# Two graph attention layers on one core: context products one double step later, tanh and relu moved out of ScalarE's steps, half of the transposed probabilities copied by VectorE

## Chip, cores and metric

The kernel runs on one core of a Trainium2 chip. The metric is the device time in microseconds (us) of one execution. Engines in the text: TensorE (PE for matmuls, PEld for weight loads), VectorE (DVE), ScalarE (ACT), GpSimd (POOL) and SyncE (SP), which only issues the DMAs.

## The reference, cut to what matters

32 graphs of 256 nodes with 384 features pass through two layers, each with layer norm, relu and a residual. Layer 0 is masked softmax attention with 6 heads of 64; layer 1 is a graph attention with 12 heads of 32, a gate and an ELU.

```python
h = relu(layernorm(x))
q, k, v = h @ Wq + bq, h @ Wk + bk, h @ Wv + bv            # 6 heads of 64
p = softmax(q @ k.T / 8 + where(adj, 0, -9e15))            # per head, 256 x 256
x = x + (p @ v) @ Wf + bf
h = relu(layernorm(x))
g = h @ W1                                                 # 12 heads of 32
th = tanh(g)
a = leaky_relu(th @ w_src + (th @ w_dst).T, 0.2)           # 256 x 256 per head
f = elu(softmax(where(adj, a, -999)) @ g + b)
gate = sigmoid(h @ H_w.T + H_b)
x = x + gate * f + (1 - gate) * h
```

## The kernel before

Two graphs form a pair (512 nodes, four tiles of 128 rows), and 16 pairs pass through a software pipeline. One body of the loop works for up to four pairs at once: pair pn (load and first layer norm), p0 (layer 0), p1 (layer 1 up to its attention) and p2 (the rest of layer 1). Every engine has its own body (`tensor_body`, `vector_body`, `scalar_body`, `gpsimd_body`, `sync_body`) with its instructions in an order written out by hand; nothing reorders them, and an instruction that waits holds all that stand behind it on its engine. Engines are tied by semaphores, one `Signal` per kind of event, counted per pair.

A body has two stages. The 11 slots hold the Q, K and V projections of p0 (one each slot) with the second half of the attention of p2 (`s_rows`, `neighbours`, `gather`), its ELU and its mix with the gate. Then come 15 steps (`STEPS`, 0 to 14): layer 0's attention of p0 with layer 1's preparation and first attention groups of p1. Behind the steps TensorE does the output products of layer 0 (`output`).

Layer 0's attention takes two steps for each two heads (a double step, i = 0 to 5; its two heads are units 2i and 2i + 1). At the even step 2i: `scores(i)` on TensorE (mask product L413, q k products L421), row maxima on VectorE (L730), exp with row sums on ScalarE (L897). At the odd step 2i + 1: reciprocals (L738) and the normalising multiplies, half on VectorE (L741) and half on ScalarE (L886). At step 2i + 2: `probs_T` on TensorE (L435), then ScalarE copies both transposed units from PSUM to `probsT` (L918). At step 2i + 3: `context(i)` on TensorE (L452), which waits for both copies. After two contexts the bank `ctx` is complete: `context_high` (ScalarE, L826) and `context_low` (VectorE, L662) take it out at steps 6, 10 and 14 (`CONTEXT`); the first context of the next chunk waits for `context_low`.

Four PSUM banks serve the scores and the transposed probabilities in turn. `scores(i + 1)` writes the two banks in which `probs_T(i - 1)` stood, so it waits, by `reader_done`, until both copies of these units are done. `probs` and `probsT` hold four units each, that is two double steps.

Work of p1 in the same steps, in each engine's order: h products at steps 0 and 1 and gate products at 3, 5, 7, 9 on TensorE; tanh of h (L907), the copy of h (L910), the relu of the normalised rows (L952, steps 0 and 1, behind the exps) and the gate's tanh (L882, one step behind the gate product, ahead of the exps) on ScalarE; the products with w_src and w_dst on GpSimd (L1042, L1043) and their sums on VectorE (L745). Step 3 makes dmax (L748) and the split of s (`s_parts`), step 4 transposes dmax on TensorE (`dT`, L510, ahead of `scores(2)` in its queue), takes its maximum and spreads it by a product (`top`), and VectorE makes `e_in` (L760 to L766), ScalarE `e_out` and `e_leak` (L921 to L923). At steps 5, 7, 9, 11 (`FACTORS`) a tile of G is made from h and these factors (L775, L777, L778 on VectorE, L1027 on GpSimd), and split into three bf16 parts X (L933, L792, L927, L1033). From step 9 on the groups of layer 1's attention run: `s_rows` (L368), `neighbours` (L604, writes Mp), `gather` (L389, L399). `acc_leave` and `divide` (L623 to L637) take the sums out. At step 12 GpSimd adds hr and y (L1020). At step 13 ScalarE normalises the next pair into `hn` (L946).

Of the kernel before, what the change touches and what calls it, by code (L numbers as in the profile page):

```python
# [33 lines left out]
P = 128  # L34
# [22 lines left out]
HY_STEP = 12  # L57
HEADS2 = UNITS // 2
CONTEXT = (6, 10, 14)
# [3 lines left out]
EXP_SLOTS, ELU_SLOTS, MIX_SLOT = ((4, 8), (4, 9), 6)  # L63
# [90 lines left out]
def graph_layers(nc, x, adj, adjT, Wq, Wk, Wv, Wf, W1, HwT, bq, bk, bv, bf, gb, w_src, w_dst, Hb, out):  # L154
# [53 lines left out]
    e_in, e_out = sb("e_in", [P, T, 3, AH]), sb("e_out", [P, T, 3, AH])  # L208
    e_leak = sb("e_leak", [P, T, AH])
# [36 lines left out]
    pt_done, pv_done = sig("pt_done", UNITS), sig("pv_done", HEADS2)  # L246
# [5 lines left out]
    th_done, h1_done, gl_done, gate_done = sig("th_done", T), sig("h1_done", T), sig("gl_done", T), sig("gate_done", T)  # L252
# [107 lines left out]
    def tensor_body(pe, p0, p1, p2):  # L360
# [144 lines left out]
        for s in range(STEPS):  # L505
# [37 lines left out]
            if p0 is not None and s % 2 == 1 and 0 <= s - 3 < UNITS:  # L543
                context((s - 3) // 2)
# [34 lines left out]
    def vector_body(dve, pn, p0, p1, p2):  # L579
# [138 lines left out]
        for s in range(STEPS):  # L718
# [7 lines left out]
            if p0 is not None and s % 2 == 0 and s < UNITS:  # L726
                for n in (s, s + 1):
# [3 lines left out]
                                            AX.X, ALU.max, negate=True).then_inc(max_done.sem, 1)  # L731
            if p0 is not None and s in CONTEXT:
# [37 lines left out]
            if p1 is not None and s in FACTORS:  # L770
# [6 lines left out]
                nc.vector.tensor_copy(G[:, t % 2, 0, :, OD:E1], e_out[:, t, 2, :].unsqueeze(2))  # L777
                nc.vector.tensor_copy(G[:, t % 2, 1, :, OD:E1], e_leak[:, t, :].unsqueeze(2)).then_inc(g1_done.sem, 1)  # L778
# [39 lines left out]
    def scalar_body(act, pn, p0, p1, p2):  # L818
# [14 lines left out]
        for slot in range(SLOTS + 1):  # L833
            if p2 is not None and slot in EXP_SLOTS:
# [42 lines left out]
        for s in range(STEPS):  # L877
            if p0 is not None and s in CONTEXT:
                context_high(CONTEXT.index(s))
            for t in at(GATE_STEPS, s - 1) if p1 is not None else ():  # L880
                act.wait_ge(gl_done.sem, gl_done.upto(p1, t + 1))
                nc.scalar.activation(gl[:, t, :], gl[:, t, :], ACT.Tanh, scale=0.5).then_inc(gate_done.sem, 1)  # L882
# [28 lines left out]
            for n in (s - 2, s - 1) if p0 is not None and s % 2 == 0 and 0 < s // 2 <= HEADS2 else ():  # L911
# [6 lines left out]
                nc.scalar.activation(probsT[:, n % 4, :, :].rearrange("p k q -> p (k q)"), o[:, :], ACT.Copy).then_inc(pt_done.sem, 1)  # L918
            if p1 is not None and s == PREPARE + 1:
# [3 lines left out]
                nc.scalar.activation(e_leak[:, :, :], e_in[:, :, 2, :], ACT.Exp, scale=LEAK, bias=shift_c[:, :]).then_inc(e_done.sem, 1)  # L923
# [15 lines left out]
            if pn is not None and s == NORM:  # L939
# [15 lines left out]
    def gpsimd_body(pool, pn, p0, p1, p2):  # L955
# [57 lines left out]
        for s in range(STEPS):  # L1013
            if p1 is not None and s == HY_STEP:
# [6 lines left out]
            if p1 is not None and s in LEAK_STEPS:  # L1021
# [158 lines left out]
```

## Time and profile before

| | us |
|---|---|
| median of 3 runs (1622.8 to 1630.54) | 1626.31 |
| profiled execution, its own time | 1620.8 |
| its span, first to last instruction | 1619.0 |
| TensorE busy | 1355.2 |
| VectorE busy | 1241.5 |
| ScalarE busy | 910.2 |
| GpSimd busy | 724.1 |

Times in a timeline are microseconds from the span's start. Matmuls overlap each other in the records, so TensorE's busy time is not the same as work at full rate. "idle before <-releaser" is the time in which the engine had nothing to run and the instruction whose end let it go on.

### The profile page before, as it was taken

How to read it: one execution, taken by the hardware profiler on the slowest of the kernel's cores; microseconds unless marked ns; L12 is line 12 of the kernel's file. 1: busy time of each engine (PE TensorE's matmuls, PEld its weight loads, DVE VectorE, ACT ScalarE, POOL GpSimd, SP SyncE). 2: the span in 40 equal slices, each digit the busy share in tenths (PEclk: the TensorE clock that was granted, in tenths of full speed). 3: DMA queues.
4: the chain of work that ended last, by engine and by line, in shares of the span. 5: the costliest groups of instructions: out<-in, count | busy, mean ns of one | idle time of the engine just before them, and what ended most of it. 6: DMA issues, size and time to landing. Idle time of an engine off the chain costs nothing.

```text
span 1619.0 us, 35012 instructions
## 1 busy us (share of the span) xinstructions
PE 1355.2 (84%) x11920; PEld 1091.1 (67%) x11920; DVE 1241.5 (77%) x3048; ACT 910.2 (56%) x2183; POOL 724.1 (45%) x799
## 2 busy tenths in 40 slices
PE   5697988889798898979889897988979898897664
PEld 4385857767586776857677685766758576685554
DVE  4338878878887887878788787878778787777876
ACT  4557474665737466483746738365574736657230
POOL 4024444545444363545446344543634445353453
PEclk9899999999999999999999999999999999999876
DMA  5000000101000010100001010000101001000000
GB/s 156 1 27 1 27 20 2 47 1 45 0 23 23 0 45 0 38 7 23 23 0 45 0 32 13 15 31 0 45 0 32 13 0 45 0 23 0 10 11 20
DMA packets 37646, 34.28 MB, mean 21 GB/s; under 512 B 18401, under 2 KB 37601, under 8 KB 37601
## 3 DMA queue, kind: packets, MB, share of 16 engines
q1 hardware_dynamic: 37600, 33.71, 6.8%
q8 instruction: 24, 0.39, 0.1%
q14 instruction: 22, 0.17, 0.0%
HBM read 21.12 MB, written 12.58 MB: 21 GB/s over the span
## 4 chain that ended last, share of the span: by engine, by line
issue 33%; POOL 22%; PE 19%; ACT 13%; DVE 11%; DMA 1%; POOLq 1%; SPq 0%; ACTq 0%; DVEq 0%
ACT probs L897 6%; PE bank L452 4%; ACT probsT L918 4%; PE bank L421 4%; DVE Mp L604 3%; POOL part L965 3%; POOL xb L1000 3%; POOL hy L1020 3%; POOL h L994 2%; POOL h L971 2%; POOL G L1043 2%; POOL G L1042 2%; PE bank L348 2%; PE bank L413 2%; DVE nmax L730 2%
## 5 line engine op out<-in xcount | busy, mean ns | idle before, releaser
L604 DVE SCALAR_TENSOR_TENSOR Mp<-bank,d_neg,adj_n 128x256 bf16<-128x256 f32 x768 | 317.8, 478 | 54.2 <-PE bank L368 52.9
L897 ACT ACTIVATE probs<-bank,nmax 128x256 f32<-128x256 f32 x384 | 177.1, 475 | 126.6 <-DVE nmax L730 126.6
L1033 POOL TENSOR_TENSOR X<-G,X 128x792 bf16<-128x792 f32 x64 | 109.6, 1712 | 261.9 <-ACT X L927 261.8
L452 PE MATMUL bank<-probsT,v_sb 128*64 128x256 f32 x768 | 117.4, 431 | 113.6 <-ACT probsT L918 113.6
L399 PE MATMUL bank<-X,Mp 128*128 128x66 bf16 x4608 | 185.7, 200 | 2.0 <-DVE Mp L604 2.0
L399 PEld LDWEIGHTS bank<-X,Mp 128*128 128x128 bf16 x4608 | 177.5, 102 | 9.3 <-issue 3.9
L730 DVE TENSOR_REDUCE nmax<-bank 128x2 f32<-128x512 f32 x192 | 123.1, 682 | 69.5 <-PE bank L421 68.5
L452 PEld LDWEIGHTS bank<-probsT,v_sb 128*64 128x64 f32 x768 | 52.1, 148 | 151.1 <-ACT probsT L918 115.3
L965 POOL TENSOR_TENSOR part<-part 128x198 f32<-128x198 f32 x128 | 75.6, 614 | 157.5 <-DVE part L625 157.5
L368 PE MATMUL bank<-sT,sel 128*128 128x256 bf16 x384 | 77.2, 284 | 58.6 <-DVE Mp L604 56.9
L1027 POOL TENSOR_TENSOR G<-h,e_leak 128x384 f32<-128x384 f32 x64 | 58.2, 919 | 141.8 <-ACT e_leak L923 136.4
L421 PE MATMUL bank<-kT,qT 64*128 64x256 f32 x768 | 117.3, 427 | 0.0
L971 POOL TENSOR_TENSOR h<-h,gb_b 128x384 f32<-128x384 f32 x64 | 69.8, 1109 | 98.0 <-DVE h L637 98.0
L861 ACT ACTIVATE qT<-bank,bq_c 128x512 f32<-128x512 f32 x48 | 33.0, 688 | 142.8 <-PE bank L350 142.8
L435 PE MATMUL bank<-ident,probs 128*128 128x128 f32 x768 | 109.3, 287 | 2.0 <-ACT probs L886 2.0
L994 POOL TENSOR_TENSOR h<-h,hr 128x384 f32<-128x384 f32 x64 | 71.2, 1132 | 86.5 <-DVE h L644 86.5
L435 PEld LDWEIGHTS bank<-ident,probs 128*128 128x128 f32 x768 | 87.7, 147 | 27.0 <-issue 24.1
L918 ACT ACTIVATE probsT<-bank 128x512 f32<-128x512 f32 x192 | 104.9, 610 | 1.0 <-PE bank L435 1.0
L421 PEld LDWEIGHTS bank<-kT,qT 64*128 64x128 f32 x768 | 70.8, 199 | 50.5 <-issue 45.1
L389 PE MATMUL bank<-X,adj_p 128*128 128x198 bf16 x768 | 80.8, 257 | 18.7 <-DVE part L625 18.7
L368 PEld LDWEIGHTS bank<-sT,sel 128*128 128x128 bf16 x384 | 23.9, 99 | 105.7 <-DVE Mp L604 69.9
L348 PE MATMUL bank<-W_hi,hT_hi 128*128 128x384 f32 x192 | 70.5, 367 | 28.4 <-ACT h L910 19.2
(149 smaller groups left out, 3938.6 us busy)
## 6 DMA issues: line engine op xcount, KB each, us to landing
x_sb<-in_x SPq DMA_DIRECT2D x16, 768.0 KB, 4.7
out<-hy SPq DMA_DIRECT2D x32, 384.0 KB, 2.4
adj_u<-in_adj SPq DMA_DIRECT2D x16, 128.0 KB, 4.4
adjT_u<-in_adjT SPq DMA_DIRECT2D x16, 128.0 KB, 2.4
y<-in_Wq SPq DMA_DIRECT2D x1, 576.0 KB, 6.0
hr<-in_Wk SPq DMA_DIRECT2D x1, 576.0 KB, 8.9
hy<-in_Wv SPq DMA_DIRECT2D x1, 576.0 KB, 9.1
gl<-in_Wf SPq DMA_DIRECT2D x1, 576.0 KB, 10.0
```

The source lines that it names most:

```text
L348: nc.tensor.matmul(o, stat_hi, mov_hi, start=c == 0, stop=False, skip_group_check=True)
L399: last = nc.tensor.matmul(o, Mp[:, n % 2, k, j, seg(i)], X[:, 2 * g + j, part, :, head + k, :], start=False, stop=False, skip_group_check= ...
L421: last = nc.tensor.matmul(o[side][:, q * NODES:(q + 1) * NODES], qT[rows, c, seg(2 * g + q)], kT[rows, c, g * NODES:(g + 1) * NODES], star ...
L435: last = nc.tensor.transpose(o[:, k * NODES + q * P:k * NODES + (q + 1) * P], probs[:, n % 4, q, seg(k)], ident[:, :])
L452: last = nc.tensor.matmul(ctx[side * HD:(side + 1) * HD, g * NODES:(g + 1) * NODES], v_sb[:, 2 * g + k, head * HD:(head + 1) * HD], probsT ...
L604: last = nc.vector.scalar_tensor_tensor(Mp[:, n % 2, k, j, :], o[:, k * NODES:(k + 1) * NODES], d_neg[:, t, head + k:head + k + 1], adj_n[ ...
L730: nc.vector.tensor_reduce(nmax[:, n % 4, :], o[:, :].rearrange("p (q k) -> p q k", q=2), AX.X, ALU.max, negate=True).then_inc(max_done.sem, 1)
L897: nc.scalar.activation(probs[:, n % 4, q, :], o[:, q * NODES:(q + 1) * NODES], ACT.Exp, bias=nmax[:, n % 4, q:q + 1], accum_out=rsum[:, n ...
L918: nc.scalar.activation(probsT[:, n % 4, :, :].rearrange("p k q -> p (k q)"), o[:, :], ACT.Copy).then_inc(pt_done.sem, 1)
L965: nc.gpsimd.tensor_tensor(part1[:, i, :, :].rearrange(flat), part1[:, i, :, :].rearrange(flat), part2[:, i, :, :].rearrange(flat), ALU.add ...
L994: nc.gpsimd.tensor_tensor(v, v, hr[:, t, :], ALU.subtract).then_inc(w1_done.sem, 1)
L1033: nc.gpsimd.tensor_tensor(X[:, t, 2, :, :, :].rearrange(f3), G[:, t % 2, :, :, :].rearrange(f3), X[:, t, 1, :, :, :].rearrange(f3), ALU.su ...
```

## The change

- Contexts come at steps 5, 7, 9, 11, 13 and 14 (`PV_STEPS`) instead of 3, 5, ..., 13. `context_high` and `context_low` come at steps 8 and 12, and the third behind the loop.
- VectorE copies each odd unit's transposed probabilities, behind the row maxima of the same even step; ScalarE copies the even unit's. `pt_done` becomes `pt0_done` and `pt1_done`.
- The gate's tanh runs in slots 1 and 2 of the next body, two tiles in one instruction, instead of in the steps.
- The relu of the normalised rows (hr) goes from ScalarE to GpSimd, at step 4. ScalarE waits for it before it writes `hn` at step 13.
- `e_leak` becomes the fourth part of `e_out`, and the two small copies into G become one maximum of `e_out` with itself over both parts.

```diff
-CONTEXT = (6, 10, 14)
+PV_STEPS = (5, 7, 9, 11, 13, 14)
+CONTEXT = (8, 12, STEPS)
+HR_STEP, HY_STEP = (4, 12)
+GATE_SLOTS = (1, 2)
 # context(i), TensorE
-            pe.wait_ge(pt_done.sem, pt_done.upto(p0, 2 * i + 2))
+            pe.wait_ge(pt0_done.sem, pt0_done.upto(p0, i + 1))
+            pe.wait_ge(pt1_done.sem, pt1_done.upto(p0, i + 1))
...
-            if p0 is not None and s % 2 == 1 and 0 <= s - 3 < UNITS:
-                context((s - 3) // 2)
+            if p0 is not None and s in PV_STEPS:
+                context(PV_STEPS.index(s))
 # VectorE, behind the row maxima of step s
+            for n in (s - 1,) if p0 is not None and s % 2 == 0 and 0 < s // 2 <= HEADS2 else ():
+                dve.wait_ge(use0.sem, use0.upto(p0, filled("PT", n)))
...
+                nc.vector.tensor_copy(probsT[:, n % 4, :, :].rearrange("p k q -> p (k q)"), o[:, :]).then_inc(pt1_done.sem, 1)
...
-                nc.vector.tensor_copy(G[:, t % 2, 0, :, OD:E1], e_out[:, t, 2, :].unsqueeze(2))
-                nc.vector.tensor_copy(G[:, t % 2, 1, :, OD:E1], e_leak[:, t, :].unsqueeze(2)).then_inc(g1_done.sem, 1)
+                nc.vector.tensor_tensor(G[:, t % 2, :, :, OD], e_out[:, t, 2:4, :], e_out[:, t, 2:4, :],
+                                        ALU.max).then_inc(g1_done.sem, 1)
...
+        if p0 is not None:
+            context_low(KC - 1)
 # ScalarE
+            if p2 is not None and slot in GATE_SLOTS:
+                t = 2 * GATE_SLOTS.index(slot)
+                act.wait_ge(gl_done.sem, gl_done.upto(p2, t + 2))
+                nc.scalar.activation(gl[:, t:t + 2, :], gl[:, t:t + 2, :], ACT.Tanh, scale=0.5).then_inc(gate_done.sem, 1)
...
-            for t in at(GATE_STEPS, s - 1) if p1 is not None else ():
-                act.wait_ge(gl_done.sem, gl_done.upto(p1, t + 1))
-                nc.scalar.activation(gl[:, t, :], gl[:, t, :], ACT.Tanh, scale=0.5).then_inc(gate_done.sem, 1)
...
-            for n in (s - 2, s - 1) if p0 is not None and s % 2 == 0 and 0 < s // 2 <= HEADS2 else ():
+            for n in (s - 2,) if p0 is not None and s % 2 == 0 and 0 < s // 2 <= HEADS2 else ():
...
+                if p1 is not None:
+                    act.wait_ge(hr_done.sem, hr_done.upto(p1, T))
...
-            if p1 is not None and s < 2:
-                if s == 0:
-                    act.wait_ge(ln2_done.sem, ln2_done.upto(p1, T))
-                for t in (2 * s, 2 * s + 1):
-                    nc.scalar.activation(hr[:, t, :], hn[:, t, :], ACT.Relu).then_inc(hr_done.sem, 1)
+        if p0 is not None:
+            context_high(KC - 1)
 # GpSimd
+            if p1 is not None and s == HR_STEP:
+                pool.wait_ge(ln2_done.sem, ln2_done.upto(p1, T))
+                settle(pool)
+                for t in range(T):
+                    nc.gpsimd.tensor_scalar(hr[:, t, :], hn[:, t, :], 0.0, None, ALU.max).then_inc(hr_done.sem, 1)
```

## Rows read from the trace of the kernel before

**Rows 1.** The page, busy time of each engine with its share of the span.
```profile
PE 1355.2 (84%) x11920; PEld 1091.1 (67%) x11920; DVE 1241.5 (77%) x3048; ACT 910.2 (56%) x2183; POOL 724.1 (45%) x799
```

**Rows 2.** Waits, whole span: who waited for whom, us, times, longest.
```profile
PE bank L452 <- ACT probsT L918: 113.6, 81, 2.7
```

**Rows 3.** Waits of TensorE between 700 and 796 us.
```profile
PE bank L452 <- ACT probsT L918: 7.0, 5, 2.3
```

**Rows 4.** Busy time by stretch: steps 4 to 14, and the projections.
```profile
699.00:737.50 38.50, 31.53 (x313) 23.10 (x311) 31.31 (x79) 29.16 (x73) 15.40 (x14) 0.96 0.00 0
...
745.00:775.70 30.70, 29.97 (x294) 25.95 (x293) 26.66 (x73) 15.07 (x28) 15.58 (x19) 1.00 0.13 43
```

**Rows 5.** Timeline of TensorE: start, duration, instruction, idle before and releaser.
```profile
705.63 0.61 PE L413 MATMUL bank<-mask,ident_b 128*128 128x512 bf16 x2
...
712.05 1.08 PE L452 MATMUL bank<-probsT,v_sb 128*64 128x256 f32 x8 [1.82 <-ACT probsT L918]
713.06 0.61 PE L413 MATMUL bank<-mask,ident_b 128*128 128x512 bf16 x2
...
792.36 1.97 PE L452 MATMUL bank<-probsT,v_sb 128*64 128x256 f32 x8 [2.32 <-ACT probsT L918]
794.26 0.47 PE L510 MATMUL bank<-ident,dmax 128*128 128x128 f32 x1
```

**Rows 6.** By stretch as rows 4, behind two like waits; PEclk third from last.
```profile
792.40:794.30 1.90, 1.90 (x9) 0.76 (x10) 1.76 (x8) 0.70 (x2) 0.00 (x0) 0.50 0.00 0
...
889.20:891.00 1.80, 1.76 (x13) 0.80 (x13) 1.66 (x8) 0.78 (x2) 0.00 (x0) 1.00 0.00 0
```

**Rows 7.** Timeline of VectorE.
```profile
707.68 1.27 DVE L730 TENSOR_REDUCE nmax<-bank 128x2 f32<-128x512 f32 x2
...
714.76 1.29 DVE L730 TENSOR_REDUCE nmax<-bank 128x2 f32<-128x512 f32 x2 [1.80 <-PE bank L421]
...
731.05 1.66 DVE L604 SCALAR_TENSOR_TENSOR Mp<-bank,d_neg,adj_n 128x256 bf16<-128x256 f32 x4 [0.66 <-PE bank L368]
...
734.60 1.65 DVE L604 SCALAR_TENSOR_TENSOR Mp<-bank,d_neg,adj_n 128x256 bf16<-128x256 f32 x4
737.57 0.75 DVE L662 SCALAR_TENSOR_TENSOR cT_lo<-bank,bv_c,cT_hi 128x512 fp32r<-128x512 f32 x1 [1.32 <-ACT cT_hi L826]
...
783.54 1.37 DVE L741 TENSOR_SCALAR probs<-probs,rinv 128x256 f32<-128x256 f32 x2
...
791.58 0.61 DVE L741 TENSOR_SCALAR probs<-probs,rinv 128x256 f32<-128x256 f32 x2
...
793.09 0.18 DVE L748 TENSOR_TENSOR dmax<-sd 128x24 f32<-128x24 f32 x1
...
796.68 1.29 DVE L730 TENSOR_REDUCE nmax<-bank 128x2 f32<-128x512 f32 x2 [1.35 <-PE bank L421]
```

**Rows 8.** Timeline of ScalarE: gate's tanh, first exp, both copies.
```profile
708.68 0.51 ACT L882 ACTIVATE gl<-gl 128x384 f32<-128x384 f32 x1
709.09 0.46 ACT L897 ACTIVATE probs<-bank,nmax 128x256 f32<-128x256 f32 x1
...
710.89 1.10 ACT L918 ACTIVATE probsT<-bank 128x512 f32<-128x512 f32 x2
```

**Rows 9.** Timeline of GpSimd: its first instruction of step 5.
```profile
801.02 1.94 POOL L1027 TENSOR_TENSOR G<-h,e_leak 128x384 f32<-128x384 f32 x2 [9.48 <-ACT e_leak L923]
```

**Rows 10.** Groups by line: busy us, mean ns of one, idle before.
```profile
L730 DVE TENSOR_REDUCE nmax<-bank 128x2 f32<-128x512 f32 x192 | 123.1, 682 | 69.5 <-PE bank L421 68.5
...
L918 ACT ACTIVATE probsT<-bank 128x512 f32<-128x512 f32 x192 | 104.9, 610 | 1.0 <-PE bank L435 1.0
...
L1020 POOL TENSOR_TENSOR hy<-hr,y 128x384 f32<-128x384 f32 x64 | 62.6, 1007 | 0.0
...
L777 DVE COPY G<-e_out 128x12 f32<-128x12 f32 x64 | 45.1, 705 | 0.0
...
L982 POOL TENSOR_SCALAR mask<-adj_u 128x1024 bf16<-128x1024 uint8 x16 | 17.6, 1098 | 40.6 <-issue 39.0 <-POOL sel L1137 0.3
```

More of the change, by code:

```diff
@@ L56 @@
 MIDDLE = 1
-HY_STEP = 12
+HR_STEP, HY_STEP = (4, 12)
 HEADS2 = UNITS // 2
-CONTEXT = (6, 10, 14)
+PV_STEPS = (5, 7, 9, 11, 13, 14)
+CONTEXT = (8, 12, STEPS)
 NORM = 13
@@ L62 @@
 NEXT_SLOT, ADJ_SLOT = (7, 8)
-EXP_SLOTS, ELU_SLOTS, MIX_SLOT = ((4, 8), (4, 9), 6)
+GATE_SLOTS, EXP_SLOTS, ELU_SLOTS, MIX_SLOT = ((1, 2), (4, 8), (4, 9), 6)
 LEAVE = tuple(min(FIRST + 2 + n, STEPS) if n < EARLY else FIRST + 1 + n for n in (2, 5, 8, 11))
@@ L207, in graph_layers @@
     u_sb, m_sb = sb("u_sb", [P, T, AH]), sb("m_sb", [P, T, AH])
-    e_in, e_out = sb("e_in", [P, T, 3, AH]), sb("e_out", [P, T, 3, AH])
-    e_leak = sb("e_leak", [P, T, AH])
+    e_in, e_out = sb("e_in", [P, T, 3, AH]), sb("e_out", [P, T, 4, AH])
     a_neg = sb("a_neg", [P, T, AH])
@@ L245, in graph_layers @@
     pn0_done, pn1_done = sig("pn0_done", UNITS), sig("pn1_done", UNITS)
-    pt_done, pv_done = sig("pt_done", UNITS), sig("pv_done", HEADS2)
+    pt0_done, pt1_done, pv_done = sig("pt0_done", HEADS2), sig("pt1_done", HEADS2), sig("pv_done", HEADS2)
     chi_done, clo_done, y_done = sig("chi_done", KC), sig("clo_done", KC), sig("y_done", T)
@@ L251, in graph_layers @@
     hi2_done, lo2_done = sig("hi2_done", KC), sig("lo2_done", KC)
-    th_done, h1_done, gl_done, gate_done = sig("th_done", T), sig("h1_done", T), sig("gl_done", T), sig("gate_done", T)
+    th_done, h1_done, gl_done, gate_done = sig("th_done", T), sig("h1_done", T), sig("gl_done", T), sig("gate_done", 2)
     tw_done, sd_done, dm_done, diag_done = sig("tw_done", T), sig("sd_done", T), sig("dm_done", 1), sig("diag_done", 1)
@@ L279, in read @@
             "A": (lo_done, k + 1), "Q": (q_done, k + 1), "K": (k_done, k + 1), "V": (v_done, k + 1),
-            "S": (exp_done, 2 * k + 2), "PT": (pt_done, k + 1), "D": (y_done, k + 1),
+            "S": (exp_done, 2 * k + 2), "PT": ((pt0_done, pt1_done)[k % 2], k // 2 + 1), "D": (y_done, k + 1),
             "E": (lo2_done, k + 1), "h": (h1_done, k + 1), "gate": (gl_done, k + 1), "sT": (sT_done, 1),
@@ L649, in mix @@
                 dve.wait_ge(w1_done.sem, w1_done.upto(p2, t + 1))
-                dve.wait_ge(gate_done.sem, gate_done.upto(p2, t + 1))
+                dve.wait_ge(gate_done.sem, gate_done.upto(p2, t // 2 + 1))
                 v = h1[:, t, :, :].rearrange("p h e -> p (h e)")
@@ L731, in vector_body @@
                                             AX.X, ALU.max, negate=True).then_inc(max_done.sem, 1)
+            for n in (s - 1,) if p0 is not None and s % 2 == 0 and 0 < s // 2 <= HEADS2 else ():
+                dve.wait_ge(use0.sem, use0.upto(p0, filled("PT", n)))
+                o = bank_of("PT", n)
+                if n >= 4:
+                    dve.wait_ge(pv_done.sem, pv_done.upto(p0, n // 2 - 1))
+                elif due(p0 - 1, HEADS2):
+                    dve.wait_ge(pv_done.sem, pv_done.upto(p0 - 1, HEADS2 - 1 + n // 2))
+                nc.vector.tensor_copy(probsT[:, n % 4, :, :].rearrange("p k q -> p (k q)"), o[:, :]).then_inc(pt1_done.sem, 1)
             if p0 is not None and s in CONTEXT:
@@ L917, in scalar_body @@
                     act.wait_ge(pv_done.sem, pv_done.upto(p0 - 1, HEADS2 - 1 + n // 2))
-                nc.scalar.activation(probsT[:, n % 4, :, :].rearrange("p k q -> p (k q)"), o[:, :], ACT.Copy).then_inc(pt_done.sem, 1)
+                nc.scalar.activation(probsT[:, n % 4, :, :].rearrange("p k q -> p (k q)"), o[:, :], ACT.Copy).then_inc(pt0_done.sem, 1)
             if p1 is not None and s == PREPARE + 1:
@@ L922, in scalar_body @@
                 nc.scalar.activation(e_out[:, :, 2, :], e_in[:, :, 2, :], ACT.Exp, bias=shift_c[:, :]).then_inc(e_done.sem, 1)
-                nc.scalar.activation(e_leak[:, :, :], e_in[:, :, 2, :], ACT.Exp, scale=LEAK, bias=shift_c[:, :]).then_inc(e_done.sem, 1)
+                nc.scalar.activation(e_out[:, :, 3, :], e_in[:, :, 2, :], ACT.Exp, scale=LEAK, bias=shift_c[:, :]).then_inc(e_done.sem, 1)
             if p1 is not None and s - MIDDLE in FACTORS:
@@ L1027, in gpsimd_body @@
                 nc.gpsimd.tensor_tensor(G[:, t % 2, 1, :, 0:OD], h1[:, t, :, :],
-                                        e_leak[:, t, :].unsqueeze(2).broadcast_to([P, AH, OD]), ALU.mult).then_inc(g2_done.sem, 1)
+                                        e_out[:, t, 3, :].unsqueeze(2).broadcast_to([P, AH, OD]), ALU.mult).then_inc(g2_done.sem, 1)
             if p1 is not None and s - MIDDLE in FACTORS:
```

## The prediction

> **What bounds the kernel now.** I read the busy shares first, then the waits, then one pair's timeline engine by engine. The busy line [rows 1] puts TensorE at 84% of the span and VectorE at 77% (1241.5 us of 1619.0), so neither is plainly the limit, and the shares don't say which stage pays. The waits do: 113.6 us of TensorE's idle time, 81 waits, end with a probsT copy on ScalarE, in front of the context products [rows 2]; in the pair I follow (700 to 796 us) it is 7.0 us in five waits [rows 3]. The stages show where work is dense [rows 4]: in the projections (745.00 to 775.70) TensorE is busy 29.97 of 30.70 us, and nothing of this change can shorten them; in the steps (699.00 to 737.50) it is 31.53 of 38.50, and VectorE nearly the same 31.31. So the steps alone can give, at most about 7 us a pair, and VectorE stands close behind TensorE there.
>
> How one double step closes: scores start at 705.63, and the next ones at 713.06, 7.43 us later, behind a context product that waited 1.82 for the copies [rows 5]. In between VectorE has the row maxima from 707.68 to 708.95 [rows 7]; ScalarE could start its first exp after the first maximum, at about 708.32, but is in the tanh until 709.1 and starts at 709.09. The exps run to 710.89 and the two copies (1.10) to 711.99 [rows 8]; the context starts at 712.05.
>
> **The change, part by part.** All moments are those of this pair, taken as after minus before.
>
> ScalarE in the steps. Four tanh (0.51 each) leave, so does one copy of two per double step, and so do the four relu of steps 0 and 1, which stand behind exps and open no wait there that I price. Exps then start 0.75 earlier, and a single copy (0.55 of the 1.10) ends them: in the double step above at 710.75, against 711.99. That is 1.25 us. The tanh go to slots 1 and 2, where ScalarE is busy 15.07 of 30.70 us [rows 4]: free. Without that cover they would cost 16 x 4 x 0.5 = 32 us.
>
> Context products two steps later. The 1.82 wait in front of them goes, but the next scores write the very banks from which those copies read, so they wait for the same two copies. What TensorE wins is the context (1.0 us) that now runs ahead of that wait, plus ScalarE's 1.25. Its own work in such a double step is 713.06 - 705.63 - 1.82 = 5.6 us, so the stall can go from the one double step entirely (1.85), as 1.0 + 1.25 is more.
>
> VectorE's copies. Six per pair, 128x512 from PSUM. The trace has no such copy; its nearest rows are the maxima over the same bank, 682 ns, and ScalarE's copy of it, 610 [rows 10]. Back to back they start 0.64 apart. I take 0.62 (ends 0.5 and 0.75): 3.7 us a pair of new work. Against it one of the small G copies goes, and the other (705 ns in the mean for 12 elements, since it sits behind GpSimd's work) becomes one maximum of 24 elements. In step 6 it ends at 708.95 + 0.62 = 709.6, before the exps (710.15 by the sum above) for which VectorE's reciprocal waits, and in step 2 likewise: nothing; in steps 4, 8, 10, 12 it pushes what stands behind it: the e_in chain, context_low, the Mp products.
>
> Relu on GpSimd. GpSimd is idle from 791.54 to 801.02 [rows 9] and the relus go there. A relu of 384 elements isn't in the trace. Below it stands the mask (1024 elements, one input, 1098 ns: by its length 0.41), above it the sum of two inputs (1007 ns) [rows 10]. I take 0.5, nearest to the mask as it has one input, so 2.0 us in all, 791.55 to 793.6; with 1.0 it is 4.0. They collide with VectorE: the pair of probs multiplies takes 0.61 at 791.58 but 1.37 at 783.54, where GpSimd's products ran [rows 7]. So I add 0.6 (the 0.76 between them, less as the relus are shorter) ahead of dmax (793.09): 793.7, and the transpose dT that TensorE's queue reaches next goes to 793.95, against 794.26 now.
>
> The Trainium skill, SBUF — State Buffer, section "Who interferes with whom", says that a VectorE instruction in a 2-port mode or with two SBUF inputs and a GpSimd one that reads SBUF exclude each other for the whole instruction; by that rule not only the multiplies but dmax and the s_parts chain behind it are exposed too, and a copy whose source is PSUM isn't. The trace agrees for the multiplies (0.61 against 1.37) and doesn't show the rest. By GPSIMD Engine Reference of the Trainium skill, section "Elementwise — side-by-side cycle accounting", a one-input body needs 1.03 cycles an element, an estimate of 0.33 us plus dispatch per relu; the sum would then be better by about 0.3 us a pair.
>
> Steps 2 to 5. TensorE now waits 2.32 before the context and runs it at 1.97 us instead of the 1.08 of 712.05; granted clock 0.50, that is 1.2 GHz, against 1.00 (2.4) after the wait of the same step a pair later [rows 5, 6]. After the change nothing fills 790.0 to 793.95: a wait of 4 us on dmax takes the place of the one on probsT, so I expect the low clock in most pairs. From the start of the scores to the maxima it is 2.05 at full clock (705.63 to 707.68), and from dT's start it is 2.42 now (794.26 to 796.68) with the clock already coming back. At half the clock throughout, 2 x 2.05 and a short dT would make 4.4; I take 3.15, as the clock returns on the way. So the maxima start at 797.1 against 796.68 [rows 5, 7]. VectorE's copy (0.62) then delays e_in, and ScalarE's missing copy (0.55) gives that back before e_out; the contexts that left win 1.0 for TensorE, which waits for VectorE here. Gain of steps 2 to 5, with 0.4 lost and some of it won back: 0.
>
> Steps 6 to 8. From level, ScalarE's 1.25 and the context ahead give the scores of step 8 a start 1.9 earlier, since they then start right behind the context. The maxima there (714.76, after a wait of 1.80) start 1.85 earlier.
>
> Steps 9 to 14. From here VectorE carries the pair. Copies of step 10 and 12 cost 2 x 0.6 = 1.2. context_low moves from 10 to 12: level, as both lie before the fifth Mp group (734.60). Gone: the 0.66 wait at 731.05, because TensorE gets its rows out earlier, and about 1.0 of the small copy behind GpSimd's work. So the group at 734.60 comes 1.85 - 1.2 + 0.66 + 1.0 = 2.3 earlier. The last context_low, with a wait of 1.32 [rows 7], goes behind the loop and isn't before the sixth group any more: that is VectorE slack, as TensorE's output products hang on the fifth. From there TensorE runs dense into the projections, which don't get shorter. 2.3 us a pair are kept.
>
> **Sum.** 15 pairs pass the steps with a successor beside them: 15 x 2.3 = 34.5. The first has no layer 1 work beside it; five double steps at some 0.6 (the copy saved) make 3. In all 37.5. The profiled execution took 1620.8 us (span 1619.0), which gives 1583.3. The median of the runs, 1626.31, is 5.5 above it, so a median may come out some 5 higher; I state 1583.
>
> **Rivals.**
> (a) No low clock and no collision worth a number: then steps 2 to 5 give 0.9 (dT at 793.4), and scores start 1.6 earlier at step 6: 3.9 a pair, 15 x 3.9 + 3 = 61.5, 1559. For it: relu could be over by 793.2, and one of the two like waits in rows 6 kept the full clock. Against: four idle microseconds are more than any of these.
> (b) Whole-instruction exclusion with relus at 1.0: VectorE's chain up to dmax alternates with four of them, dT comes near 795.4, 1.5 later than forecast, and 2.3 falls to 0.8 a pair: 15 x 0.8 + 3 = 15, 1606. This is what the rule of the skill above would do with the relu at the price of a two-input operation. For it: 1.37 against 0.61. Against: one input only.
> (c) The waits just move: scores wait for the copies as long as the context did, because VectorE's copy is now the last of the two. Gain 0 to 5: 1618. It needs VectorE's copy to end after ScalarE's; in step 6 it ends at 708.95 + 0.62 = 709.6, well before.
> (d) Slower: VectorE is the path of the steps already. Its 7.2 us without work in 38.5 [rows 4] are latencies that stay, and the copies of steps 4, 8, 10 and 12 come on top, less what the small copies give back: 4 x 0.62 - 0.7 = 1.8 a pair, 15 x 1.8 = 27, 1648. It decides if the maxima's 1.80 wait at 714.76 is not given back by then; for it the near equality of both engines in rows 4, against it that wait, which is for TensorE.
>
> **Numbers.** Forecast 0.42 (own range 1568 to 1600), (a) 0.23, (b) 0.15, (c) 0.08, (d) 0.12. A change of 0.5%, 8 us, is about what a measurement of this kernel can tell from none. Faster takes the forecast, (a) and most of (b), 0.78; same 0.10; slower 0.12. The range 1545 to 1626 leaves out (d) and the far end of (a).
>
> **What would show it.** Waits of TensorE on probsT fall from 113.6 to below 30 us, now in front of the mask product of the scores. A new wait on dmax in front of dT, near 4 us a pair (16 x 4 = 60), with granted clock 0.5 behind it. VectorE's copies at 0.5 to 0.75 us; relus at 0.4 to 1.0; the wait of the maxima for scores (68.5 us or so in total before) small; VectorE busy about 1241.5 + 59 - 20 = 1280. A period of 95.5 us a pair becomes 93.2. Wrong if dT starts before 793 in this frame or after 795, if the fifth Mp group gains under 1 us, or if the projections take other than 30.7 us.

## The result, and the profile after

The changed kernel takes 1615.91 us (median of 5 runs, 1615.16 to 1617.93) against 1624.90 for the kernel before (median of 5; the three runs of the table above are among them); the ratio is 0.9943, 95% interval [0.9926, 0.9959]. It is faster by 9 us, where 37.5 were forecast. One of the four runs of experiment 9 below was disturbed (1610.58 us, at a lower granted clock) and is left out of its median. The two profiled executions have spans of 1613.4 and 1619.0 us, so their traces can show only 5.6 of the 9 us.

Busy time on the page of the changed kernel; it answers to [rows 1]:

```profile
PE 1367.6 (85%) x11872; PEld 1103.0 (68%) x11920; DVE 1298.1 (80%) x3080; ACT 834.9 (52%) x1991; POOL 798.5 (49%) x863
```

VectorE is up by 56.6 us (the copies), GpSimd by 74.4 (the relus), ScalarE down by 75.3. The waits of TensorE, whole span, as in [rows 2]; the 113.6 us in front of the contexts are gone, and others stand in their place:

```profile
PE bank L368 <- DVE Mp L605: 63.4, 69, 5.7
PE bank L511 <- DVE dmax L757: 56.1, 16, 3.6
...
PE bank L435 <- ACT probs L898: 19.3, 17, 2.0
...
PE bank L389 <- DVE part L626: 17.1, 18, 2.0
...
PE bank L413 <- ACT probsT L930: 8.8, 17, 2.0
```

The scores hardly wait for the copies (8.8 us), and dT waits 3.5 us a pair for dmax. These last waits are the new ones: in the kernel before, dT waited 3.1 us in all and L435 waited 2.0, while the waits for Mp (56.9) and for part (18.7) were there already. Two moved operations in the groups by line (busy, mean ns), answering to the bounds in [rows 10]:

```profile
L1029 POOL TENSOR_SCALAR hr<-hn 128x384 f32<-128x384 f32 x64 | 75.2, 1197 | 0.0
...
L740 DVE COPY probsT<-bank 128x512 f32<-128x512 f32 x96 | 65.4, 681 | 6.7 <-PE bank L435 6.4
```

**Where the 9 us are.** The copy of sT on ScalarE happens once a pair, so the distances between its starts are the periods:

| kernel | first start, us | following pairs, us | mean of 13 | behind the last start |
|---|---|---|---|---|
| before | 142.25 | 95.2 to 95.8 (first 94.2) | 95.57 | 58.0 |
| changed | 135.83 | 94.8 and 96.4 in turn | 95.56 | 57.0 |

(The mean is from the second start to the 15th: 236.44 to 1478.83, and 230.36 to 1472.61.) A pair in the steady loop gained nothing. 6.4 us came before the first start, in the first pair, which has no layer 1 work beside it, and 1.0 behind the last; the first interval (0.3 us longer) and the last one (83.8 against 82.2) gave 1.9 of that back. So the question is where the forecast 2.3 us of each steady pair went.

One pair of each kernel shows it. The maxima of steps 0 and 2, dmax, then the maxima of steps 4, 6 and 8 and the fifth Mp group in VectorE's timeline of the changed kernel (start, duration):

```profile
681.25 1.28 DVE L731 TENSOR_REDUCE nmax<-bank 128x2 f32<-128x512 f32 x2
...
689.29 1.28 DVE L731 TENSOR_REDUCE nmax<-bank 128x2 f32<-128x512 f32 x2
...
694.02 0.18 DVE L757 TENSOR_TENSOR dmax<-sd 128x24 f32<-128x24 f32 x1
...
697.68 1.29 DVE L731 TENSOR_REDUCE nmax<-bank 128x2 f32<-128x512 f32 x2 [1.39 <-PE bank L421]
...
703.89 1.27 DVE L731 TENSOR_REDUCE nmax<-bank 128x2 f32<-128x512 f32 x2
...
708.78 1.29 DVE L731 TENSOR_REDUCE nmax<-bank 128x2 f32<-128x512 f32 x2 [0.35 <-PE bank L421]
...
728.96 1.64 DVE L605 SCALAR_TENSOR_TENSOR Mp<-bank,d_neg,adj_n 128x256 bf16<-128x256 f32 x4
```

The same for the kernel before, steps 0, dmax and 4 of the pair whose later rows are in [rows 7]:

```profile
686.22 1.28 DVE L730 TENSOR_REDUCE nmax<-bank 128x2 f32<-128x512 f32 x2
...
698.76 0.18 DVE L748 TENSOR_TENSOR dmax<-sd 128x24 f32<-128x24 f32 x1
...
700.92 1.29 DVE L730 TENSOR_REDUCE nmax<-bank 128x2 f32<-128x512 f32 x2
```

Counted from the maxima of step 0, in this pair of each kernel:

| point | before | changed | gained so far | forecast |
|---|---|---|---|---|
| dmax | 12.54 | 12.77 | -0.2 | -0.6 |
| maxima, step 4 | 14.70 | 16.43 | -1.7 | -0.4 |
| maxima, step 6 | 21.46 | 22.64 | -1.2 | 0 |
| maxima, step 8 | 28.54 | 27.53 | +1.0 | +1.85 |
| fifth Mp group | 48.38 | 47.71 | +0.7 | +2.3 |
| first output product | 51.28 | 51.73 | -0.45 | +2.3 |

From step 6 to step 8 the change does what it was forecast to do, 2.2 us. It loses before and behind.

One pair is not enough here, because pairs of one kernel differ. In the kernel before, the distance from dmax to the maxima of step 4 is 2.15 us in seven of the 13 steady pairs and 3.6 to 3.7 in the other six (the pair in [rows 7]: 793.09 to 796.68); the pair above is one of the seven. In the changed kernel it is 3.1 to 3.7 in all 13. The same distances as means over the 13 steady pairs:

| point | before | changed | gained so far |
|---|---|---|---|
| dmax | 12.53 | 12.75 | -0.2 |
| maxima, step 4 | 15.37 | 16.22 | -0.85 |
| maxima, step 6 | 22.13 | 22.62 | -0.5 |
| maxima, step 8 | 29.78 | 27.51 | +2.3 |
| fifth Mp group | 49.54 | 47.69 | +1.85 |
| first output product | 52.44 | 52.53 | -0.1 |
| next maxima, step 0 | 95.46 | 95.55 | -0.1 |

In the mean the change does win 1.85 us up to the fifth Mp group, where 2.3 were forecast. Most of the shortfall lies between that group and the first output product: 2.90 us before, 4.84 now.

**Before: dT.** TensorE's timeline in steps 3 and 4 of this pair:

```profile
694.35 0.45 PE L511 MATMUL bank<-ident,dmax 128*128 128x128 f32 x1 [3.62 <-DVE dmax L757]
695.01 0.63 PE L413 MATMUL bank<-mask,ident_b 128*128 128x512 bf16 x1 [0.22 <-issue]
695.57 2.08 PE L421 MATMUL bank<-kT,qT 64*128 64x256 f32 x8
```

Nothing fills the time until dmax any more, and the q k products behind take 2.08 us where they take 1.13 at full clock. In the pair of the kernel before, the context stood in the gap behind a wait of 2.30 us, and the clock held; in six pairs of 13 it didn't there either. So in the mean this low clock costs 0.6 us more than before (3.48 against 2.84 from dmax to the maxima), and not the 1.5 of the pair shown.

**Behind: the sixth context.** TensorE from acc_leave(0) to the output products, changed kernel:

```profile
729.10 1.19 PE L389 MATMUL bank<-X,adj_p 128*128 128x198 bf16 x12 [0.81 <-DVE part L626]
730.13 0.92 PE L399 MATMUL bank<-X,Mp 128*128 128x66 bf16 x24
730.98 1.08 PE L453 MATMUL bank<-probsT,v_sb 128*64 128x256 f32 x8
732.00 0.39 PE L368 MATMUL bank<-sT,sel 128*128 128x256 bf16 x2
732.23 0.91 PE L399 MATMUL bank<-X,Mp 128*128 128x66 bf16 x24
732.98 0.42 PE L348 MATMUL bank<-Wf_hi,cT_hi 128*128 128x384 f32 x1
```

And the kernel before:

```profile
734.74 1.19 PE L389 MATMUL bank<-X,adj_p 128*128 128x198 bf16 x12 [0.24 <-DVE part L625]
735.77 0.92 PE L399 MATMUL bank<-X,Mp 128*128 128x66 bf16 x24
736.53 0.38 PE L368 MATMUL bank<-sT,sel 128*128 128x256 bf16 x2
736.75 0.91 PE L399 MATMUL bank<-X,Mp 128*128 128x66 bf16 x24
737.50 0.42 PE L348 MATMUL bank<-Wf_hi,cT_hi 128*128 128x384 f32 x1
```

From the release of the fourth gather it is 3.88 us to the output products, and 2.76 before. The 1.1 us between are the context of step 14, which runs where TensorE waits for nobody; step 13 has the fifth context now, where the sixth stood. In every second pair (seven of the 13) the low clock comes on top, as in the pair ahead of this one:

```profile
632.79 2.16 PE L389 MATMUL bank<-X,adj_p 128*128 128x198 bf16 x12 [0.94 <-DVE part L626]
634.74 1.52 PE L399 MATMUL bank<-X,Mp 128*128 128x66 bf16 x24
...
638.19 0.42 PE L348 MATMUL bank<-Wf_hi,cT_hi 128*128 128x384 f32 x1
```

Here it is 5.40 us from the gather to the output products. In the kernel before, these two rows take 1.19 and 0.92 in every steady pair. The two causes together are the 1.94 us of the table of means: 1.1 for the context in each pair, and 1.5 for the clock in every second one. Stretches of TensorE in the changed kernel: the first is in the pair above, the second in the pair of 96.4 us ahead of it, over its fourth gather (busy, PEclk third from last):

```profile
724.50:727.70 3.20, 3.20 (x35) 0.55 0.00 0
...
632.80:636.20 3.40, 3.40 (x37) 0.52 0.00 0
```

In the first the low clock (0.55, near the lower level of 1.2 GHz) lies on the third gather and a context, ahead of a wait; in the second on the fourth gather itself, on the chain.

### The profile page after: what moved, and what is told of

It is laid out like the page before. It is cut to its first block, busy times and chain, and to the rows that moved or that the text cites. A ratio compares the mean times of both kernels' runs of the same rounds, so it can differ in the third digit from the quotient of the medians.

```text
span 1613.4 us, 35025 instructions
## 1 busy us (share of the span) xinstructions
PE 1367.6 (85%) x11872; PEld 1103.0 (68%) x11920; DVE 1298.1 (80%) x3080; ACT 834.9 (52%) x1991; POOL 798.5 (49%) x863
## 4 chain that ended last, share of the span: by engine, by line
issue 31%; DVE 20%; PE 18%; POOL 17%; ACT 12%; DMA 1%; SPq 0%; POOLq 0%; DVEq 0%; ACTq 0%
ACT probs L909 5%; PE bank L421 3%; DVE Mp L605 3%; POOL part L976 3%; DVE nmax L731 3%; POOL xb L1011 3%; POOL hy L1036 3%; PE bank L348 3%; POOL h L982 2%; PE bank L350 2%; PE bank L349 2%; PE bank L435 2%; DVE sd L754 2%; DVE hT_lo L715 2%; PE bank L399 1%
## 5 line engine op out<-in xcount | busy, mean ns | idle before, releaser
L435 PE MATMUL bank<-ident,probs 128*128 128x128 f32 x768 | 108.0, 285 | 19.3 <-ACT probs L898 19.3
L421 PE MATMUL bank<-kT,qT 64*128 64x256 f32 x768 | 123.8, 446 | 0.0
L435 PEld LDWEIGHTS bank<-ident,probs 128*128 128x128 f32 x768 | 87.8, 148 | 43.4 <-ACT probs L898 23.6
L368 PEld LDWEIGHTS bank<-sT,sel 128*128 128x128 bf16 x384 | 22.5, 99 | 123.5 <-DVE Mp L605 93.5
L389 PE MATMUL bank<-X,adj_p 128*128 128x198 bf16 x768 | 86.8, 269 | 17.1 <-DVE part L626 17.1
L939 ACT ACTIVATE X<-G 128x792 bf16<-128x792 f32 x64 | 55.9, 873 | 80.3 <-DVE G L801 80.3
L1043 POOL TENSOR_TENSOR G<-h,e_out 128x384 f32<-128x384 f32 x64 | 58.2, 919 | 76.3 <-ACT e_out L935 70.9
L348 PE MATMUL bank<-W_hi,hT_hi 128*128 128x384 f32 x192 | 70.4, 367 | 28.1 <-ACT h L922 18.7
L389 PEld LDWEIGHTS bank<-X,adj_p 128*128 128x128 bf16 x768 | 71.5, 105 | 29.5 <-DVE part L626 25.1
```

The source lines that it names most:

```text
L348: nc.tensor.matmul(o, stat_hi, mov_hi, start=c == 0, stop=False, skip_group_check=True)
L389: nc.tensor.matmul(acc[i][:, NH * E1:2 * NH * E1], adj_p[:, 2 * g + j, seg(i)], X[:, 2 * g + j, part, 1, first:first + NH, :], start=j == ...
L421: last = nc.tensor.matmul(o[side][:, q * NODES:(q + 1) * NODES], qT[rows, c, seg(2 * g + q)], kT[rows, c, g * NODES:(g + 1) * NODES], star ...
L435: last = nc.tensor.transpose(o[:, k * NODES + q * P:k * NODES + (q + 1) * P], probs[:, n % 4, q, seg(k)], ident[:, :])
```

## The experiments

All times are medians of 3 to 10 runs, and each ratio is against runs of the kernel before that were taken beside them, with a median of 1625 to 1626 us. "Idle matmuls" write a bank that is free and are never read.

**1. Sixth context in step 13.**

```diff
-PV_STEPS = (5, 7, 9, 11, 13, 14)
+PV_STEPS = (5, 7, 9, 11, 13)
                 s_rows(s - FIRST, p1)
+            if p0 is not None and s == 13:
+                context(HEADS2 - 1)
```

> Only the sixth context moves from step 14 to step 13, between s_rows(4) and the fourth gather, where TensorE waits 0.8 to 0.9 us for acc_leave anyway. Theory 1 (the end of the steps takes the gain back: that context stands between the fourth and fifth gather, on the chain from acc_leave(0) to the output products): the output products start 0.8 to 1.0 us earlier after acc_leave, 15 pairs, so 1616 becomes 1601 to 1605. Theory 2 (VectorE's copies are the price, wherever the contexts stand): within 3 us of 1616.

1597.67 us, ratio 0.9820 [0.9791, 0.9850]: 18 us below the changed kernel, by moving four pairs of matmuls. Two pairs of three are at 93.7 us, the third at 95.9. TensorE in a pair of 93.7:

```profile
719.96 0.39 PE L368 MATMUL bank<-sT,sel 128*128 128x256 bf16 x2 [0.39 <-DVE Mp L607]
720.28 1.08 PE L453 MATMUL bank<-probsT,v_sb 128*64 128x256 f32 x8
721.94 1.19 PE L389 MATMUL bank<-X,adj_p 128*128 128x198 bf16 x12 [0.57 <-DVE part L628]
722.97 0.92 PE L399 MATMUL bank<-X,Mp 128*128 128x66 bf16 x24
723.73 0.38 PE L368 MATMUL bank<-sT,sel 128*128 128x256 bf16 x2
```

The context fills the wait for acc_leave, and in this pair TensorE still waits 0.57 behind it. The median is 3 us under what was expected; theory 2 is out. The edit does two things at once: from the fourth gather to the output products it is 2.76 us again, and that gather is at full clock in every pair. Experiments 6 and 7 take the two apart.

**2. Relu of hr back on ScalarE** (steps 0 and 1, as in the kernel before; the wait for it at step 13 goes).

```diff
+            if p1 is not None and s < 2:
+                if s == 0:
+                    act.wait_ge(ln2_done.sem, ln2_done.upto(p1, T))
+                for t in (2 * s, 2 * s + 1):
+                    nc.scalar.activation(hr[:, t, :], hn[:, t, :], ACT.Relu).then_inc(hr_done.sem, 1)
...
-            if p1 is not None and s == HR_STEP:
...
-                    nc.gpsimd.tensor_scalar(hr[:, t, :], hn[:, t, :], 0.0, None, ALU.max).then_inc(hr_done.sem, 1)
```

> The relu of hr goes back to ScalarE at steps 0 and 1, all else as in the changed kernel. Theory 1: dmax comes 0.3 us earlier per pair, and the low clock behind it stays, so 1609 to 1616. Rival 3 (the relus of 1.2 us on GpSimd are what holds the steady pairs): 1600 or less. If ScalarE misses the relief instead: above 1620.

1609.01 us, 0.9914 [0.9883, 0.9944]. Within what theory 1 gave, but two of its five runs took 1616.6 and 1617.4 and the interval overlaps that of the changed kernel, so these 7 us aren't settled. In the profiled run the steady pairs did not get shorter (94.6 to 96.2, mean 95.6); the last two starts and the end did (1552.66 against 1556.40, and 54.5 behind it against 57.0).

**3. Contexts at their old steps**, the rest kept (the third context_high and context_low go back into the loop):

```diff
-PV_STEPS = (5, 7, 9, 11, 13, 14)
-CONTEXT = (8, 12, STEPS)
+PV_STEPS = (3, 5, 7, 9, 11, 13)
+CONTEXT = (6, 10, 14)
```

> Contexts and context_high/low at their old steps, the rest of the change kept. Theory 1: TensorE waits for probsT in front of the contexts again, less than before as ScalarE has one copy (about 4 us a pair, not 7); the gain of 2.1 us at the fifth Mp group falls to about 1, but the 1.0 us of the sixth context behind it is back, so 1610 to 1618, no worse than the change. If moving the contexts is what pays in the steady pairs: 1630 or more. Theory 2: 1616 to 1625.

1620.10 us, 0.9958 [0.9938, 0.9978]: 4 us over the changed kernel with overlapping intervals, a little outside 1610 to 1618 and far from 1630. TensorE waits 77.3 us for probsT here. The late contexts are worth little as the change placed them, and 22 us with the sixth one in step 13 (1620.1 against 1597.7).

**4. All copies on ScalarE**, as before the change, the rest kept.

```diff
-            for n in (s - 1,) if p0 is not None and s % 2 == 0 and 0 < s // 2 <= HEADS2 else ():
...
-                nc.vector.tensor_copy(probsT[:, n % 4, :, :].rearrange("p k q -> p (k q)"), o[:, :]).then_inc(pt1_done.sem, 1)
...
-            for n in (s - 2,) if p0 is not None and s % 2 == 0 and 0 < s // 2 <= HEADS2 else ():
+            for n in (s - 2, s - 1) if p0 is not None and s % 2 == 0 and 0 < s // 2 <= HEADS2 else ():
```

> ScalarE makes all copies again, contexts late, tanh and relu out of ScalarE's steps. Theory 2: VectorE loses 0.68 x 6 = 4.1 us a pair of work, at least half of it on the path, so 1585 or less. Theory 1: the scores wait for ScalarE's second copy (0.5 us more a double step), VectorE is earlier in steps 8 to 12 by up to 1.2 us, of which the low clock and the sixth context leave little: 1608 to 1620.

1613.74 us (1608.24 to 1619.45), 0.9916 [0.9887, 0.9946]. The interval overlaps that of the changed kernel, so the difference isn't settled; what theory 2 needed (1585) is excluded.

**5. Idle matmuls at step 12**, in the changed kernel:

```diff
+            if p0 is not None and p1 is not None and s == 12:
+                pe.wait_ge(*reader_done(p0, "D", 0))
+                for r in range(12):
+                    nc.tensor.matmul(bank_of("D", 0)[:, 0:NODES], ident_b[:, :],
+                                     sel[:, 0:2, :].rearrange("p a b -> p (a b)"), start=True, stop=True,
+                                     skip_group_check=True)
```

> The changed kernel plus 12 idle matmuls (128x256 bf16, about 1.3 us at full clock, result never used) at step 12, between the transposes and s_rows(3), where TensorE waits 1.98 us. Theory 1b (the pairs of 96.4 us lose 1.5 us against those of 94.85 because the granted clock is 0.50 in steps 12 to 14): all steady pairs near 94.85, so 1616 becomes 1604 to 1608. Rival (the longer pairs have another cause, or the filler delays s_rows): 1616 or above.

1615.60 us, 0.9946 [0.9932, 0.9959]: nothing, and the pairs are still at 94.9 and 96.4. A miss. The context behind the filler now runs at full clock, but the fourth gather doesn't:

```profile
632.99 2.16 PE L389 MATMUL bank<-X,adj_p 128*128 128x198 bf16 x12 [1.58 <-DVE part L631]
634.95 1.52 PE L399 MATMUL bank<-X,Mp 128*128 128x66 bf16 x24
```

**6. More of them at step 13**, 8 between s_rows(4) and the fourth gather, beside the 12 above.

```diff
+            if p0 is not None and p1 is not None and s == 13:
+                for r in range(8):
+                    nc.tensor.matmul(bank_of("D", 0)[:, 0:NODES], ident_b[:, :],
...
```

> The changed kernel, its sixth context left at step 14, plus 12 idle matmuls at step 12 and 8 more at step 13 between s_rows(4) and the fourth gather. With the filler at step 12 alone the low clock only moved: the fourth gather still took 2.16 + 1.52 us instead of 1.19 + 0.92 in the pairs of 96.4 us. If the clock's share is real: all steady pairs at 94.9, 1616 becomes 1602 to 1607, and the 1.1 us a pair that remain against the kernel with the sixth context in step 13 are that context's place. Rival (the long pairs come from something else): 1614 or more.

1610.29 us (1609.82 to 1611.46), 0.9910 [0.9890, 0.9930]: 5.6 less than the changed kernel, and short of what was expected. The fourth gather has its clock back (the same two rows as above):

```profile
633.78 1.19 PE L389 MATMUL bank<-X,adj_p 128*128 128x198 bf16 x12 [0.71 <-DVE part L636]
634.81 0.92 PE L399 MATMUL bank<-X,Mp 128*128 128x66 bf16 x24
```

No pair takes 96.4 any more, but several take 95.6 to 95.9 instead of 94.9; the mean falls from 95.56 to 95.02. So taking the low clock off that gather wins about 0.5 us a pair with this filler. That is less than the 0.8 that it costs in the trace of the changed kernel; the maxima of step 6 come 0.2 us later in the mean (22.81 against 22.62).

**7. Sixth context in step 13 with the 12 idle matmuls at step 12.**

The edit is that of experiment 1 and that of experiment 5 together.

> Sixth context in step 13 and the same filler at step 12. Theory 1b: the one long pair in three (95.9 against 93.7) goes, 5 x 2.2 = 11 us less than the 1597.7 of the kernel without filler: 1585 to 1591. Rival: 1597.

1591.44 us, 0.9797 [0.9768, 0.9827]. 6 us less than experiment 1, where 7 to 13 were expected; the two intervals overlap. The pairs of 95.9 are gone (93.5 to 94.6). This kernel and that of experiment 6 both have the full clock at the fourth gather; they differ by the context's place and eight idle matmuls, and by 18.9 us (1610.29 against 1591.44). So the place is worth about that much at full clock, with what the eight cost in it; 1.1 us of it are seen in each steady pair (mean 93.90 against 95.02).

**8. The same, and 24 idle matmuls at step 4 ahead of dT.**

```diff
+                for r in range(24 if p0 is not None else 0):
+                    nc.tensor.matmul(bank_of("dT", 0)[:, 0:NODES], ident_b[:, :],
...
                 pe.wait_ge(dm_done.sem, dm_done.upto(p1, 1))
```

> As the last, and 24 more idle matmuls (2.6 us at full clock) at step 4 ahead of dT, in the 3.6 us in which TensorE waits for dmax. If the low clock behind that wait (scores of step 4 at 0.5 to 0.7) holds the chain: maxima of step 4 1.0 to 1.3 us earlier, part of it kept, 1570 to 1582. If VectorE's e_in chain and the e_out wait hide it: 1585 to 1591, like the last.

1591.13 us, 0.9791 [0.9761, 0.9821]: nothing more. Yet it did its work at step 4: in the pair looked at, the maxima start 2.2 us behind dmax (590.44 to 592.63) and not 3.7. The pairs are at 94.3 to 94.9 all the same; 12 of them have an idle of up to 1.6 us of TensorE at the adj_p product (14.9 us in all), put down to its own issue. The steps themselves are as short as in the fastest kernel below where its clock holds (49.3 us from the maxima of step 0 to the first output product, against 49.1), but from there to the next maxima it is 45.2 us and not 43.0. What makes the idle stays open.

**9. Sixth context in step 13, relu on ScalarE.**

The edits of experiments 1 and 2 together.

> Sixth context in step 13, relu of hr on ScalarE at steps 0 and 1. The relu's place was worth 7 us beside the changed kernel, almost all behind the last pair's start, where GpSimd's 4.8 us of relu stand before the G work with nothing else to hide them. So 1590 to 1594 from 1597.7. If it is the steady pairs' collision instead: the same total but shorter periods than 93.7.

1579.16 us (median of the three undisturbed runs, 1575.94 to 1582.42), 0.9712 [0.9673, 0.9751], the fastest of all: 37 us below the changed kernel. That is more than the two alone (18 and 7) and more than expected, and it comes in the steady pairs (mean 93.11 against 94.35 in experiment 1), not behind the last start (57.8 against 54.7). Half of the steady pairs are at 92.1, the others at 93.4 and 94.5, and one at 96.2. What the pairs of 92.1 have is the full clock behind dT. TensorE at steps 4, then its stretch there, then the maxima of step 4, in a pair of 92.1:

```profile
683.36 0.30 PE L511 MATMUL bank<-ident,dmax 128*128 128x128 f32 x1 [3.34 <-DVE dmax L759]
683.80 0.38 PE L413 MATMUL bank<-mask,ident_b 128*128 128x512 bf16 x1
684.11 1.13 PE L421 MATMUL bank<-kT,qT 64*128 64x256 f32 x8
```

```profile
683.20:685.00 1.80, 1.50 (x10) 1.00 0.00 0
```

```profile
683.03 0.18 DVE L759 TENSOR_TENSOR dmax<-sd 128x24 f32<-128x24 f32 x1
...
685.27 1.29 DVE L733 TENSOR_REDUCE nmax<-bank 128x2 f32<-128x512 f32 x2 [0.22 <-PE bank L421]
```

The wait is 3.34 us, nearly as long as the 3.62 above, but the clock stays at 1.00, and from dmax to the maxima it is 2.24 us and not 3.66. In experiment 1, from the third pair on, two pairs of three have 3.67 there; the third has 2.4 to 2.6, but then 7.2 us to the maxima of step 6, where the pairs of 92.1 take 6.2. Not all pairs of this kernel are so: the one behind waits 3.34 us for dmax too, has a clock of 0.50 (775.20 to 778.90) and takes 3.67 to its maxima. In experiment 2, with the same relu and the sixth context at step 14, the clock was 0.55 there in the pair looked at (694.80 to 698.20), so the relu's engine alone doesn't decide it. What decides it isn't shown; a filler at one place moves the low clock to another (experiments 5, 6 and 12), which suggests that the sequence around the loop does.

**10. Experiment 9 with all copies on ScalarE.**

The edit of experiment 4 on top.

> Sixth context in step 13, relu and all six probsT copy pairs on ScalarE, tanh in the slots. Price of VectorE's copies: 4.1 us of work a pair. If VectorE is the path of steps 8 to 12 (theory: 2 copies x 0.6 = 1.2 us a pair): 1562 to 1572 from 1580.8. If ScalarE's second copy stands in front of the scores instead: 1581 to 1595.

1585.20 us (1580.23 to 1588.30), 0.9743 [0.9714, 0.9772]. 6 us more, with overlapping intervals. VectorE's 4.1 us of copies a pair cost nothing that shows, and win little.

**11. Experiment 9 with the gate's tanh back in ScalarE's steps** (`gate_done` counted per tile again).

```diff
-            if p2 is not None and slot in GATE_SLOTS:
...
-                nc.scalar.activation(gl[:, t:t + 2, :], gl[:, t:t + 2, :], ACT.Tanh, scale=0.5).then_inc(gate_done.sem, 1)
...
+            for t in at(GATE_STEPS, s - 1) if p1 is not None else ():
+                act.wait_ge(gl_done.sem, gl_done.upto(p1, t + 1))
+                nc.scalar.activation(gl[:, t, :], gl[:, t, :], ACT.Tanh, scale=0.5).then_inc(gate_done.sem, 1)
```

> Sixth context in step 13, relu on ScalarE, and the gate's tanh back in ScalarE's steps ahead of the exps. If the tanh's 0.5 us ahead of the exps is on the path in steps 6 and 8: 2 x 0.5 x 15 = 15 us more, 1590 to 1598. If the copy's relief alone does: 1579 to 1585.

1598.75 us (1597.82 to 1600.83), 0.9835 [0.9815, 0.9854]: 20 us more. The tanh in front of the exps was on the path, as forecast; of ScalarE's relief, its removal is the part that is shown to pay.

**12. Experiment 9 with the 12 idle matmuls at step 12.**

The edit of experiment 5 on top.

> Sixth context in step 13, relu on ScalarE, and the 12 idle matmuls at step 12. Of its steady pairs (92.1, 93.4 and 94.5 us) the 94.5 ones carry a low clock in steps 12 to 14; without it 1575 to 1579 from 1580.8. Rival: the low clock of step 4 moves onto more pairs, 1581 to 1590.

1589.38 us, 0.9770 [0.9742, 0.9797]: 10 us more, with intervals that overlap at their ends and runs that don't overlap (1584.25 to 1591.54); the rival was right. The pairs are at 93.4 and 94.4 in turn, with none at 92.1: the filler takes the low clock off one place and puts it on others.

## Why the prediction was wrong

The direction was right (0.78 for faster); the size was not: 1583 forecast, range 1545 to 1626, 1615.9 measured, with 37.5 us forecast against 9.

- **Bound.** TensorE's waits on probsT as the thing to win: right, they fell from 113.6 to 8.8 us. That the projections don't get shorter: right (from the first output product to the next maxima of step 0 it is 43.0 us in the mean of both kernels).
- **ScalarE's relief, contexts late, steps 6 to 8.** Right, 2.2 us in the pair and 2.8 in the mean, against 1.85. Experiment 11 gives the tanh 20 us, experiments 1 and 3 the late contexts 22.
- **VectorE's copies.** 0.62 forecast, 0.68 measured. The forecast charged 1.2 us a pair for steps 10 and 12; from step 8 to the fifth Mp group 0.3 us were lost (0.4 in the mean) where 0.45 were to be gained. The small copy behind GpSimd's work was to give 1.0 back, and no row had shown that price. It gave nothing: its successor takes 728 ns in the mean, as much as before (705), and what is gone is the other copy, of 171 ns. Rival (d), VectorE as the path, fell with experiments 4 and 10.
- **Relu on GpSimd.** Mis-sized: 0.5 us taken, 1.20 measured, above even the two-input row (1007 ns). dmax nevertheless came only 0.2 us later (0.6 forecast).
- **Steps 2 to 5.** The second failing step, and a small one. The low clock behind dT was foreseen and well sized (3.4 us from dmax to the maxima of step 4 forecast, 3.48 measured). But I had set it against a pair of before whose own clock was low (a 1.97 us context in [rows 5]), as if every pair had it; [rows 6] had shown that not every pair does, and seven of 13 don't. So the maxima of step 4 lost 0.85 us in the mean where 0.4 was taken, and the net of steps 2 to 5 is -0.5, not 0 (-1.2 in the pair shown).
- **"TensorE's output products hang on the fifth Mp group."** This is the step that failed. It took the distance from that group to the output products as unchanged, and it grew from 2.90 to 4.84 us in the mean: 1.94 us a pair, 29 us over 15 pairs, as much as the 28.5 us between the forecast and the measured gain (the other misses nearly cancel). The sixth context had moved from step 13, where it filled the wait for acc_leave, to step 14, where it doesn't: 1.1 us a pair, 17 us in all, which no term of the sum held. Experiment 1, which puts it back into step 13, gives 18 back, and experiments 6 and 7 give 18.9 to its place at full clock. The kernel's code and the change's step list showed it; the sum counted what left the front of each double step and not what arrived at the end.
- **The clock at the end of the steps.** Not in the sum either: the fourth gather at low clock in every second pair, 0.8 us a pair in the mean. Experiment 6 gives back about 0.5 of it.
- **The first pair.** 3 us forecast, 6.4 measured. Which part of the change made it more wasn't looked into.
- **The rivals.** (a) is out, as the low clock came. (b) had GpSimd's relus push dT 1.5 us back, and dmax came 0.2 late. (c) gave 1618, the number nearest to the 1615.9, but by another mechanism: the scores were to wait for the copies as long as the contexts had, and they wait 8.8 us in all. So its nearness is chance.

With the sixth context in step 13 the change is worth 28 us, and with the relu left on ScalarE 46. The forecast's 1583 lies near the second by chance: that kernel doesn't move the relus, and its gain hangs on a clock that the sum did not have.

**The rule on shared ports.** The prediction weighed the Trainium skill, SBUF — State Buffer, section "Who interferes with whom", by which the two engines lock each other out of the shared ports. The multiplies (L750) went from 0.61 to 0.86 us for two with the relus beside them, and one of the s_parts subtractions from 208 to 394 ns in the mean, so some waiting of VectorE on GpSimd is seen here. It is small beside the 1.2 us that each relu takes, and the other subtraction (208 ns) and dmax (183 ns) kept their times beside the relus; exclusion of all of them for a whole relu is not what this trace shows. The estimate of 0.33 us a relu plus dispatch from GPSIMD Engine Reference of the Trainium skill (section "Elementwise — side-by-side cycle accounting"), which the sum did not use, is far below the 1.20 measured; the measurement decides.

## What to carry to other kernels

When work is moved later in a pipelined loop, follow it to the end: the last piece lands where the first never stood, and what counts is whether the engine was waiting there. A wait that work used to fill can be worse than the work, since the clock may fall behind it. Compare means over the steady pairs of both kernels: a single pair of the old one may be one with the low clock, as in the forecast, or one without it, as in the first table above, and each misleads in its own way. Of an engine's relief, look at which instruction stood ahead of the chain (here the tanh before the exps), and leave the rest where it is.

## What the runs showed that was not expected

- A one-input maximum of 128x384 f32 on GpSimd took 1197 ns, more than a two-input sum of the same size (1004 ns in the same kernel).
- A 3.34 us wait of TensorE was followed by a granted clock of 1.00 in one kernel and a 3.37 us wait by 0.55 in another. Pairs of one kernel differ as well: in that of experiment 9, equal waits of 3.34 us were followed by 2.24 us and by 3.67 us to the maxima. Filling one wait with idle matmuls moved the low clock to another (experiments 5, 6 and 12): added work for the clock cost 10 us in the fastest kernel won 6 in experiments 6 and 7, and nothing in experiments 5 and 8.
